# A two-layer transformer: how the reciprocals of the softmax sums reach the output rows of the first attention

**Profile.** How to read it: one execution, slowest core, us unless ns; L and a number is a source line. 1 busy time by engine, 2 the same in 40 slices (tenths; PEclk the granted TensorE clock), 3 DMA queues, 4 the chain that set the end, 5 groups by cost and what they waited for, 6 DMA issues and landing times. The chain is left out here.

```text
span 3713.6 us, 76513 instructions
## 1 busy us (share of the span) xinstructions
PE 3164.8 (85%) x23839; PEld 2511.1 (68%) x23840; DVE 2612.8 (70%) x7259; ACT 2022.7 (54%) x4933; POOL 1414.4 (38%) x1776
## 2 busy tenths in 40 slices
PE   5999999999999963999981688888888889548998
PEld 3777777677777753699970477777777777547777
DVE  4898888989888856733336678877877877552444
ACT  3666666666666622155540567667666667213443
POOL 1111111111111111277761566666666667214430
PEclk9999999999999965999995899999999989657999
DMA  3000000000000002011113000000000000011111
GB/s 84 1 1 0 0 0 0 0 0 0 0 0 0 1 12 93 14 47 47 46 53 89 1 2 2 1 2 2 1 2 2 1 2 2 29 69 32 39 38 29
DMA packets 75265, 69.39 MB, mean 19 GB/s; under 512 B 17681, under 2 KB 66961, under 8 KB 74401
## 3 DMA queue, kind: packets, MB, share of 16 engines
q1 hardware_dynamic: 53744, 35.79, 3.3%
q0 software_dynamic: 12832, 26.31, 2.6%
q10 hardware_dynamic: 8448, 4.20, 0.4%
HBM read 44.76 MB, written 21.50 MB: 18 GB/s over the span
## 5 line engine op out<-in xcount | busy, mean ns | idle before, releaser
L529 ACT ACTIVATE PN<-duo,nmax 128x512 f32<-128x512 f32 (+3 forms) x1024 | 526.5, 526 | 370.7 <-DVE nmax L415 366.5
L1574 DVE TENSOR_SCALAR PT<-duo 128x384 int32<-128x384 int32 (+1 forms) x768 | 413.5, 593 | 224.8 <-PE duo L1763 217.9
L498 POOL TENSOR_TENSOR RB<-rec,one 128x256 f32<-128x256 f32 x256 | 156.7, 612 | 1089.3 <-DVE rec L423 1089.3
L415 DVE CUSTOM_DVE_ANT_0 duo<-duo,maskW 128x512 f32<-128x512 f32 (+3 forms) x1024 | 470.2, 520 | 32.9 <-PE duo L594 32.7
L1651 ACT ACTIVATE PT<-PT 128x384 f32<-128x384 f32 (+1 forms) x768 | 374.3, 558 | 152.3 <-DVE PT L1574 152.3
L593 PE MATMUL duo<-KH,QS 128*128 128x256 f32 (+2 forms) x1024 | 372.1, 374 | 5.1 <-ACT PN L529 1.7
L614 PE MATMUL duo<-ident,PN 128*128 128x128 f32 x2560 | 360.7, 279 | 12.8 <-DVE PT L436 11.6
L614 PEld LDWEIGHTS duo<-ident,PN 128*128 128x128 f32 x2560 | 277.9, 141 | 92.5 <-DVE PT L436 55.6
L627 PE MATMUL duo<-PT,V 128*64 128x512 f32 (+3 forms) x2048 | 332.0, 445 | 0.2
L436 DVE COPY PT<-duo 128x512 f32<-128x512 f32 x384 | 261.1, 680 | 88.5 <-PE duo L614 83.2
L1472 POOL TENSOR_TENSOR PT<-PT,Dg 128x256 f32<-128x256 f32 x256 | 196.5, 768 | 326.9 <-ACT PT L1651 322.1
(11 more groups left out here) (375 smaller groups left out, 7942.5 us busy)
## 6 DMA issues: line engine op xcount, KB each, us to landing
rows<-hn_h SPq DMA_DIRECT2D x32, 256.0 KB, 2.3
W<-in_w SPq DMA_DIRECT2D x3, 1792.0 KB, 13.0
X<-in_x SPq DMA_DIRECT2D x16, 256.0 KB, 5.5
yg<-ffn SPq DMA_DIRECT2D x16, 256.0 KB, 3.7
yg<-ffn ACTq DMA_DIRECT2D x16, 256.0 KB, 4.1
Y<-in_w SPq DMA_DIRECT2D x2, 2048.0 KB, 10.0
out<-X SPq DMA_DIRECT2D x16, 256.0 KB, 2.3
hg<-rows,idx POOLq DMA_INDIRECT x136, 2.6
```

Source lines behind the costliest of these rows:

```text
L415: ins = nc.vector.tensor_tensor_reduce(out=tile, in0=tile, in1=maskW[:, (NT - 1 - i) * P:S], scale=-1.0, scalar=-MASKED, op0=ALU.add, op1= ...
L529: ins = act.activation(PN[:, h % 4, pc:pc + (i + 1) * P], bank[(3 * h + k) % SRING][:, c:c + (i + 1) * P], ACT.Exp, bias=nmax[:, h % 2, i: ...
L1574: nc.vector.tensor_scalar(PT[:, h % PRING, c:c + w].bitcast(I32), bank[(3 * h + k) % SRING][:, m:m + w].bitcast(I32), 0x7FFFFFFF, None, AL ...
```

**Old kernel.**

| | before |
|---|---|
| median of three runs | 3715.48 us |
| profiled execution, its own time | 3715.29 us |
| span of its trace | 3713.6 us |
| TensorE (PE) busy over the span | 3164.8 us (85%) |
| VectorE (DVE) busy | 2612.8 us (70%) |
| ScalarE (ACT) busy | 2022.7 us (54%) |
| GpSimd (POOL) busy | 1414.4 us (38%) |
| POOL RB<-rec,one, 256 instructions | 156.7 us busy |
| PE duo<-PT,V (value products), 2048 instructions | 332.0 us busy |

**Task.**

```python
H, S, D_MODEL, D_HEAD = (16, 512, 128, 64)
q = jnp.einsum('bsd,hde->bhse', Q, WQ)
k = jnp.einsum('btd,hde->bhte', K, WK)
v = jnp.einsum('btd,hde->bhte', V, WV)
scale = q.shape[-1] ** (-0.5)
scores = jnp.einsum('bhse,bhte->bhst', q, k) * scale
causal = jnp.tril(jnp.ones((s_q, s_kv), dtype=bool))
scores = jnp.where(causal, scores, -jnp.inf)
wei = jax.nn.softmax(scores, axis=-1)
out = jnp.einsum('bhst,bhte->bhse', wei, v)
out = out.transpose(0, 2, 1, 3).reshape(b, s_q, -1)
return out @ WO
```

**Modification.** The unit R, the tile RB and GpSimd's part are gone. VectorE takes the reciprocals of both heads of a pair at once. TensorE transposes these eight columns (128 x 8) once to eight rows in an unused corner of the second score bank, between two score tiles of the next odd step; VectorE copies the eight rows to a small tile RT ahead of a semaphore that the exponentials wait for; SyncE writes RT to DRAM and reads it back twice, spread over 64 partitions for each head, into RS. All eight value products of a pair are issued in the odd step. The units of a pair are now five, so their use of the two banks alternates from pair to pair. The parts left out only adjust waits.

```diff
--- before.py
+++ after.py
@@ -313,9 +313,10 @@
             PN = sb(mem, "PN", [P, 4, SWID])
             PT = sb(mem, "PT", [P, 2, 2, SWID])
             RS = sb(mem, "RS", [P, 2, S])
-            RB = sb(mem, "RB", [P, 2, NT, P])
+            RT = sb(mem, "RT", [2 * NT, 2, P])
             OT = sb(mem, "OT", [P, NP0, S])
             gcol = sb(mem, "gcol", [P, 1])
+            recd = nc.dram_tensor("recd0", (2, 2, S), F32, kind="Internal").ap()
             AT = OT[:, NP0 - 1, :]
 
             TILES = [(3, 0, 0, S, 6 * P), (2, 1, 0, 3 * P, 3 * P), (0, 2, 0, 2 * P, 0), (1, 2, 2 * P, 2 * P, P)]
@@ -326,18 +327,21 @@
                      [(0, 2, 2), (0, 3, 2), (1, 2, 2), (1, 3, 2)]]
             R = len(UNITS)
             ON_ACT = (1, 3)
-            NU, NA, ND = R + 1, len(ON_ACT), R + 1 - len(ON_ACT)
-            EVEN_D, ODD_D, EVEN_A, ODD_A = ((R, 0), (2, "q", 4), ("q", 1), (3,))
-
-
-
-            (s_mask, s_blank, s_chain, s_var, s_rstd, s_norm, s_xt, s_h, s_hh, s_hl, s_qp, s_qh, s_ql, s_s, s_mx, s_e, s_rc, s_rb, s_t, s_ta, s_td, s_o,
+            NU, NA, ND = R, len(ON_ACT), R - len(ON_ACT)
+            EVEN_D, ODD_D, EVEN_A, ODD_A = ((0,), (2, "q", 4), (1, "q"), (3,))
+
+
+
+            (s_mask, s_blank, s_chain, s_var, s_rstd, s_norm, s_xt, s_h, s_hh, s_hl, s_qp, s_qh, s_ql, s_s, s_mx, s_e, s_rc, s_rw, s_t, s_ta, s_td, s_o,
              s_oc, s_y, s_at, s_ax, s_x, s_gate) = (sem(f"a0_{n}") for n in (
-                 "mask", "blank", "chain", "var", "rstd", "norm", "xt", "h", "hh", "hl", "qp", "qh", "ql", "s", "mx", "e", "rc", "rb", "t", "ta", "td",
+                 "mask", "blank", "chain", "var", "rstd", "norm", "xt", "h", "hh", "hl", "qp", "qh", "ql", "s", "mx", "e", "rc", "rw", "t", "ta", "td",
                  "o", "oc", "y", "at", "ax", "x", "gate"))
+            s_rs = [sem(f"a0_rs{n}") for n in range(2)]
             SRING, TBANK, TRING, YB, O, MISC = 3, 3, 2, bank[5], bank[6], bank[7]
             Y_STEP, ROWS_STEP, X_STEP, XT_STEP = 5, 6, 7, H0 - 5
             AFTER = X_STEP + 1
+            RBANK = bank[1][0:2 * NT, 3 * P:4 * P]
+            RLATE = B * H0 * 3 + 1
 
             def unit_taken(eng, b, p, u):
 
@@ -347,14 +351,12 @@
                     eng.wait_ge(s_td, (b * NP0 + p) * ND + [v for v in range(NU) if v not in ON_ACT].index(u) + 1)
 
             def unit_target(p, u):
-                if u == R:
-                    return RS[:, p % 2, :]
                 if u == 4:
                     return PT[:, p % 2, :, SCOL[2]:SWID]
                 return PT[:, p % 2, u // 2, (u % 2) * S:(u % 2 + 1) * S]
 
             def unit_bank(p, u):
-                return bank[TBANK + u % TRING]
+                return bank[TBANK + (p * NU + u) % TRING]
 
             def unit_source(p, u):
                 return unit_bank(p, u).rearrange("p (h s) -> p h s", h=2) if u == 4 else unit_bank(p, u)
@@ -386,6 +388,26 @@
                 return b if h == H0 + step else None
 
             with nc.Block() as block:
+                @block.sync
+                def _(sp):
+                    def spread(b, p, first):
+                        slot = p % 2
+                        head = b * H0 + 2 * p + 3
+                        sp.wait_ge(s_mx, head * 3 + 2 if head < B * H0 else RLATE)
+                        if not (first and p < 2):
+                            sp.wait_ge(s_oc, b * NP0 + p - 1)
+                        sp.dma_start(recd[slot].rearrange("h (i p) -> (h i) p", p=P), RT[:, slot, :]).then_inc(s_rw, 16)
+                        sp.wait_ge(s_rw, 16 * (b * NP0 + p + 1))
+                        for hh in range(2):
+                            sp.dma_start(RS[64 * hh:64 * hh + 64, slot, :], recd[slot, hh:hh + 1, :].broadcast_to([HD0, S]))\
+                                .then_inc(s_rs[slot], 16)
+
+                    for b in range(B):
+                        for p in range(NP0):
+                            spread(b, p, b == 0)
+                    for slot in range(2):
+                        sp.wait_ge(s_rs[slot], 32 * B * (NP0 // 2))
+
                 @block.vector
                 def _(dve):
                     def stats(b):
@@ -415,25 +437,32 @@
                             ins = nc.vector.tensor_tensor_reduce(out=tile, in0=tile, in1=maskW[:, (NT - 1 - i) * P:S], scale=-1.0,
                                                                  scalar=-MASKED, op0=ALU.add, op1=ALU.min,
                                                                  accum_out=nmax[:, h % 2, i:i + 1])
+                            if n == 1 and h % 2 and due(h // 2 - 1, first):
+                                ins = rows_out(b, h // 2 - 1, first)
                             if n != 2:
                                 ins.then_inc(s_mx, 1)
 
-                    def divide(b, h):
-                        dve.wait_ge(s_e, (b * H0 + h + 1) * 3)
-                        nc.vector.reciprocal(rec[:, h % 4, :], rsum[:, h % 4, :]).then_inc(s_rc, 1)
+                    def divide(b, p, first):
+                        dve.wait_ge(s_e, (b * H0 + 2 * p + 2) * 3)
+                        c = slice(2 * (p % 2), 2 * (p % 2) + 2)
+                        nc.vector.reciprocal(rec[:, c, :], rsum[:, c, :]).then_inc(s_rc, 1)
 
                     def weigh(b, p, first):
                         dve.wait_ge(s_o, b * NP0 + p + 1)
-                        unit_taken(dve, b, p, R)
+                        dve.wait_ge(s_rs[p % 2], 32 * (b * (NP0 // 2) + p // 2 + 1))
                         if p >= 0 and not first:
                             dve.wait_ge(s_y, (b - 1) * NP0 + p + 1)
                         nc.vector.tensor_tensor(OT[:, p % NP0, :], O, RS[:, p % 2, :], ALU.mult).then_inc(s_oc, 1)
 
                     def take(b, p, u, first):
                         dve.wait_ge(s_t, (b * NP0 + p) * NU + u + 1)
-                        if u != R:
-                            buffer_free(dve, b, p, first)
+                        buffer_free(dve, b, p, first)
                         nc.vector.tensor_copy(unit_target(p, u), unit_source(p, u)).then_inc(s_td, 1)
+
+                    def rows_out(b, p, first):
+                        if not (first and p < 2):
+                            dve.wait_ge(s_rw, 16 * (b * NP0 + p - 1))
+                        return nc.vector.tensor_copy(RT[:, p % 2, :], RBANK)
 
                     def begin(dve):
                         dve.wait_ge(s_mask, 1)
@@ -451,21 +480,24 @@
                             nc.vector.tensor_copy(gcol[:, :], modT[:, 4, bass.ds(e, 1)]).then_inc(s_gate, 1)
                         if h < H0:
                             maxima(b, h, first)
+                        elif h == H0 + 1:
+                            dve.wait_ge(s_s, RLATE)
+                            rows_out(b, NP0 - 1, first).then_inc(s_mx, 1)
                         e = ending(b, h, X_STEP, first)
                         if e is not None:
                             dve.wait_ge(s_ax, e + 1)
                             xb = X[:, bass.ds(e * NT, NT), :]
                             nc.vector.tensor_tensor(xb, YB.rearrange("p (i d) -> p i d", i=NT), xb, ALU.add).then_inc(s_x, 1)
-                        if h <= H0 and not (first and h == 0):
-                            divide(b, h - 1)
+                        if not odd and h <= H0 and not (first and h == 0):
+                            divide(b, p - 1, first)
                         for u in EVEN_D if not odd else ODD_D:
                             if u == "q":
                                 if p + 1 < NP0:
                                     queries_low(b, p + 1)
                                 elif nxt is not None:
                                     queries_low(nxt, 0)
-                            elif due(p - (2 if u == R else 1), first):
-                                take(b, p - (2 if u == R else 1), u, first)
+                            elif due(p - 1, first):
+                                take(b, p - 1, u, first)
                         if nxt is not None:
                             if h == XT_STEP - 7:
                                 stats(nxt)
@@ -489,14 +521,6 @@
                         norm_pool(pool, s_var, s_rstd, 1)
 
                     def step(pool, b, h, first, nxt):
-                        if h < H0:
-                            pool.wait_ge(s_rc, b * H0 + h + 1)
-                            if not (first and h < 4):
-                                pool.wait_ge(s_t, (b * NP0 + h // 2 - 1) * NU)
-                            hh = h % 2
-                            wide = rec[:, h % 4, :].unsqueeze(2).broadcast_to([P, NT, HD0])
-                            pool.tensor_tensor(RB[:, (h // 2) % 2, :, hh * HD0:(hh + 1) * HD0], wide, one[:, :].unsqueeze(2).broadcast_to([P, NT, HD0]),
-                                               ALU.mult).then_inc(s_rb, 1)
                         if nxt is not None and h == XT_STEP - 6:
                             norm_pool(pool, s_var, s_rstd, nxt + 1)
 
...
```

(49 more changed lines are left out.)

**Predicted.** The first attention was taken as bound by TensorE: a net 0.55 us a pair over 128 pairs gives 70 us, less 10 given back. It predicted 3655 us, between 3628 and 3695 with 8 chances in 10.

**Effect.** Change in run time: -2.3%.

The changed kernel takes 3629.86 us (median; 3627.16 to 3631.36) against 3714.52 us for the kernel before in the same comparison. The ratio is 0.9771, with a 95% interval of 0.9754 to 0.9788: 84.7 us less. In the traces the span falls from 3713.6 to 3625.4 us.

What follows compares the result with a forecast made beforehand.

Steps and rivals of the forecast that it cites:

- TensorE as the limit: First attention: TensorE (99.00 us busy of 100) sets the time; VectorE falls from about 8.5 to 8.0 us a pair, under TensorE's 9.0.
- Unit R's time on TensorE: First attention, each pair: removing four loads and transposes saves 0.75 us, 0.58 of loads and 0.17 of gap.
- The small transpose: Between score tiles: one added load and transpose of eight columns costs TensorE an estimated 0.30 us a pair.
- Joining the values: Value products of a pair: joining their two halves saves TensorE one more switch, about 0.1 us.
- Given back: First attention: the even step becomes short and the odd one long, which takes 10 us off the saving.
- The four terms: TensorE: 0.75 us a pair removed, 0.30 added, about 0.1 saved by joining; 10 us given back in all.
- The forecast's way to a slower kernel: Odd step: TensorE waits 0.8 us a pair for VectorE or DRAM, about 3747 us; slower by over 0.2%: 0.07.
- The copy of the rows and the DRAM trip: VectorE's eight-row copy takes at most some 0.3 us; DRAM has over two steps of about 4.7 us, no wait.
- it frees nothing: First attention: GpSimd's spreading is off the path, so removing it saves no time.

**Why the prediction was right, and where its terms were not.**

**What the change did.** The kernel fell from 3714.5 to 3629.9 us, ratio 0.9771, because TensorE, which sets the pace of the first attention, has 0.63 us less to do in each of 128 pairs of heads (8.89 us a pair for 9.52), and because one reordering on ScalarE keeps this from turning into a wait. With the value products put back into two halves, and all else as changed, the kernel took 3668.3 us: moving the reciprocals off TensorE, with the new order, is worth 46 us, and joining the value products 38 us more. With only ScalarE's order put back it took 3726.1 us, no gain at all. So the cause is the three parts together: the two that save TensorE's time gain nothing between them without the third. What the first of them gains with the old order was not run.

**TensorE as the limit: right.** The prediction took the stage to be bound by TensorE (99.00 us busy of 100) and not by VectorE (89.69). When VectorE in the kernel before copied only 8 of the 512 columns of unit R (the transposed reciprocals) to RS, VectorE fell to 84.70 us of 100 and the time stayed (ratio 0.9995, interval 0.9986 to 1.0005). When unit R made one transpose for four, with VectorE's copy whole, the time fell by 29 us (ratio 0.9919).

**Unit R's time on TensorE: too large.** It was put at 0.75 us a pair, the stretch from its first load to the first value load. In the run with the values in two halves, the stretch from the last query load to the first value load is 0.54 us, and in the kernel before 0.98: removing R takes off 0.44. A gap at the switch to the values stays, and it is 0.36 us in place of 0.17. The run with one transpose for four shows the same: 0.44 us less loading, 0.33 less time a pair.

**The small transpose: too dear.** The one transpose of eight columns that takes the place of unit R was put at 0.30 us a pair. The scores of the odd step, up to the next transposes, take 1.41 us with it (434.04 to 435.45 in the changed kernel; 1.42 with the values in two halves) and 1.31 without: it costs about 0.11. The two errors partly cancel, and R against the small transpose is 0.33 us a pair where 0.45 was forecast; with the values in two halves a pair takes 9.19 us for 9.52, and these two stretches are all that differs.

**Joining the values: too cheap.** Issuing all eight value products of a pair in one block was put at 0.1 us a pair and is 0.27 to 0.30 (9.19 us a pair in halves, 8.89 joined). It saves 0.30 us at the switch from the queries to the values, which is the dearer one, and 0.14 in the products themselves, and the transposes behind take 0.17 more. The Trainium skill states (TensorEngine Tiling (Array Packing), Key Properties) that changing the tiling mode drains TensorE. The traces agree in part: each entry into the 64-column value products and each exit has a gap, 0.17 to 0.36 us going in and 0.17 to 0.39 coming out. But weight loads inside the block also stand 0.18 to 0.29 us apart, so the gaps alone do not show a drain.

**Given back: the wrong sign.** 10 us were taken off for the uneven steps. Instead a whole item gained 5.64 us where eight plain pairs explain 5.04: 0.6 us an item more, some 10 us in all. The four terms together were 0.55 us a pair less 10 us, 60 us in all, against the 85 measured; the largest single shortfall is the joining, some 25 us. So the mechanism was right and three of its sizes and one sign were not: the measured 3629.9 us lies 25 us below the forecast of 3655 and only 2 us above the lower end of its range, which is partly luck.

**What was overlooked.** Beyond its 67.27 us of 100 the prediction does not speak of ScalarE. The diff swaps the copy of unit 1 and the next queries there, and without this the short even step brings TensorE to unit 3 before ScalarE has emptied the bank that units 1 and 3 share. The forecast's way to a slower kernel was a wait of 0.8 us a pair in the odd step; that is what the swap avoids. With the old order the wait is 0.79 us a pair and the time 3726 us. That the forecast's 0.8 is so near is luck: it was not worked out, and it was laid to VectorE or the DRAM trip, while the wait is for ScalarE. TensorE comes to these transposes 1.71 us earlier in a pair than before, and ScalarE in its old order is ready only 0.47 us earlier; in the new order it is ready 1.70 us earlier.

**The copy of the rows and the DRAM trip: right.** The copy of the eight rows takes 0.27 us on VectorE, forecast at 0.3 at most, and the two reads of 128 KB land 2.9 us after their issue, some 8 us before they are used. They cost nothing that the trace shows, though HBM reads rise from 44.76 to 78.32 MB. That they are free was read from the trace and not tested by a run without them.

**What stays open.** The order of ScalarE was not tried alone in the kernel before. In its plain pair TensorE has no wait for the copy of unit 1, so I expect little, but that is argued and not shown. GpSimd's spreading was not taken out alone either; that it frees nothing rests on the stretches above, which account for the whole 0.33 us.

**What to carry to other kernels.**

Where one engine is full, its saving is real only if the engines that hand it buffers are ready earlier by the same amount. So for each stretch that gets shorter, look for the buffer that is reused across it, and for the place of its release in the other engine's queue; a swap in a queue with slack can be worth more than the work removed. When parts of such a change are tried one by one, each can look useless: here joining alone was slower (1.0069), and everything but the swap was no gain (1.0034). And price a removed block by the distance between its neighbours after it is gone, with the gap of the new switch in it, not by its own length.

**What the hardware showed that was not expected.**

The gap ahead of the 64-column value loads depends on what ran before: 0.17 us after four or more fp32 transposes, 0.29 after one, 0.36 straight after the fp32r queries. A 128 x 8 weight load takes 0.08 us against 0.14 for 128 x 128, sixteen times fewer columns for a little over half the time; the transpose behind it is as long as a full one (0.27 us), but stands between score tiles, and all that it costs there is about 0.11.

The granted clock of the windows compared is 1.00 (full, 2.4 GHz) in every kernel here, also in those in which TensorE waits 0.4 to 0.8 us in every pair.
